# Routed expert tiles: up weights as the stationary operand, and five shared chunks ahead of the tiles

### Which function is being tuned?

```python
x = x + attention(layernorm(x))               # 16 heads of 8, rotary embedding
xf = layernorm(x).reshape(-1, 128)            # 4096 tokens
gates = sigmoid(xf @ Wg)                      # 8 experts
vals, idx = top_k(gates, 2)
vals = vals / vals.sum(axis=-1, keepdims=True)
w = zeros((T, 8)).at[arange(T)[:, None], idx].add(vals)
shared = silu(xf @ Ws1) * (xf @ Ws3) @ Ws2
h = silu(einsum('td,edf->tef', xf, We1)) * einsum('td,edf->tef', xf, We3)
routed = einsum('tef,efd,te->td', h, We2, w)
x = x + ((shared + routed) / 3).reshape(B, S, D)
```

### What was edited?

Each tile's up weights are copied by VectorE, at the address of the tile's expert, into one of three buffers (WB). From there TensorE takes them as the stationary operand in four pieces of 128 columns, with the transposed tokens as the moving one, so that the inner values come out with the inner index on the partitions. Silu and product follow in that layout, and the product is the stationary operand of the down matmuls at once; its transposes and their copy are gone. The up results have three PSUM banks instead of two and the down results two instead of one. The stored rows of tile i - 2 are taken out behind silu of tile i, where those of tile i - 3 were taken out ahead of it. The shared chunks ahead of the tiles are five, and the first of the three behind starts after the last tile's down matmuls.

```diff
-SH1 = 3
+SH1 = 5
...
-        THID = vx_flat[:, 2 * CH:2 * CH + 2 * F].rearrange("p (n f) -> p n f", n=2)
+        THID = vx_flat[:, 2 * CH:2 * CH + 3 * F].rearrange("p (n f) -> p n f", n=3)
+        WB = [vx_flat[:, at:at + 2 * F] for at in (2 * CH + 3 * F, 2 * CH + 5 * F, 2 * F)]
...
-        UP, TX, TH, TD, RM = 0, 2, 4, 6, 7
+        UP, TX, TD, RM = 0, (3, 6), 4, 7
+        NUP, NTD = 3, 2
...
             for i in range(NTILES):
                 if i + 2 < NTILES:
                     tokens_T(i + 2)
-                if i >= 3:
-                    rows_out(i - 3)
                 gated(i)
-            for i in range(NTILES - 3, NTILES):
+                if i >= 2:
+                    rows_out(i - 2)
+            for i in range(NTILES - 2, NTILES):
                 rows_out(i)
...
             def hidden(i):
 
-                if i >= 2:
-                    dve.wait_ge(th_ok, i - 1)
+                if i >= 3:
+                    dve.wait_ge(td_ok, i - 2)
                 dve.wait_ge(ts_ok, i + 1)
-                dve.tensor_tensor(THID[:, i % 2, :], TSIL[:, i % 2, :], ps[:, UP + i % 2, F:2 * F],
+                dve.tensor_tensor(THID[:, i % 3, :], TSIL[:, i % 2, :], ps[:, UP + i % NUP, F:2 * F],
                                   op=ALU.mult).then_inc(tm_ok, 1)
 
-            def hidden_T(i):
-
-                if i >= 2:
-                    dve.wait_ge(td_ok, i - 1)
-                dve.wait_ge(th_ok, i + 1)
-                dve.tensor_copy(HT[:, i % 2, :, :], ps[:, TH + i % 2, 0:FH * P].rearrange("p (f t) -> p f t", f=FH)
-                                ).then_inc(the_ok, 1)
-
+            def weights(i):
+
+                if i % SLOTS == 0:
+                    dve.wait_ge(eid_ok, i // SLOTS + 1)
+                e = dve.value_load(EID[0:1, i // SLOTS, i % SLOTS:i % SLOTS + 1], min_val=0, max_val=NE - 1)
+                if i >= 3:
+                    dve.wait_ge(tu_ok, i - 2)
+                dve.tensor_copy(WB[i % 3], up_flat[:, bass.ds((e + 1) * (2 * F), 2 * F)]).then_inc(wb_ok, 1)
...
-            for i in range(NTILES + 1):
-                if i >= 1:
-                    hidden_T(i - 1)
-                if i < NTILES:
-                    hidden(i)
+            weights(0)
+            weights(1)
+            for i in range(NTILES):
+                if i + 2 < NTILES:
+                    weights(i + 2)
+                hidden(i)
                 if i == 0:
                     route_slots(1)
...
-            def tile_up(i, e):
-
+            def tile_up(i):
+
+                pe.wait_ge(wb_ok, i + 1)
                 pe.wait_ge(txe_ok, i + 1)
-                if i >= 2:
-                    pe.wait_ge(tm_ok, i - 1)
-                mm(ps[:, UP + i % 2, :], XT[:, i % 3, :], up_flat[:, bass.ds((e + 1) * (2 * F), 2 * F)],
-                   start=True, stop=True).then_inc(tu_ok, 1)
-
-            def hidden_T(i):
+                if i >= NUP:
+                    pe.wait_ge(tm_ok, i - NUP + 1)
+                for q in range(2 * FH):
+                    last = mm(ps[:, UP + i % NUP, q * P:(q + 1) * P], WB[i % 3][:, q * P:(q + 1) * P], XT[:, i % 3, :],
+                              start=True, stop=True)
+                last.then_inc(tu_ok, 1)
+
+            def tile_down(i, e):
 
                 pe.wait_ge(tm_ok, i + 1)
-                if i >= 2:
-                    pe.wait_ge(the_ok, i - 1)
+                if i >= NTD:
+                    pe.wait_ge(tde_ok, i - NTD + 1)
                 else:
                     pe.wait_ge(yr_ok, SH1)
                 for v in range(FH):
-                    last = pe.transpose(ps[:, TH + i % 2, v * P:(v + 1) * P], THID[:, i % 2, v * P:(v + 1) * P], ident)
-                last.then_inc(th_ok, 1)
-
-            def tile_down(i, e):
-
-                pe.wait_ge(the_ok, i + 1)
-                if i:
-                    pe.wait_ge(tde_ok, i)
-                for v in range(FH):
-                    last = mm(ps[:, TD, 0:D], HT[:, i % 2, v, :], dn_flat[:, bass.ds((e + 1) * (FH * D) + v * D, D)],
-                              start=v == 0, stop=v == FH - 1)
+                    last = mm(ps[:, TD + i % NTD, 0:D], THID[:, i % 3, v * P:(v + 1) * P],
+                              dn_flat[:, bass.ds((e + 1) * (FH * D) + v * D, D)], start=v == 0, stop=v == FH - 1)
                 last.then_inc(td_ok, 1)
...
                 if i < NTILES:
-                    tile_up(i, experts[i])
+                    tile_up(i)
                     if i + 1 < NTILES:
                         experts[i + 1] = expert(i + 1)
-                elif i == NTILES:
-                    shared_up(SH1)
-                if 0 <= i - 1 < NTILES:
-                    hidden_T(i - 1)
                 if i >= 2:
                     tile_down(i - 2, experts[i - 2])
+            shared_up(SH1)
```

More of the change, by code:

```diff
@@ L117, in layer_kernel @@
         XT = tok[:, 0:3 * P].rearrange("p (n t) -> p n t", n=3)
-        HT = tok[:, 3 * P:7 * P].rearrange("p (n f t) -> p n f t", n=2, f=FH)
         YS = late[:, :].rearrange("p (n a d) -> p n a d", n=2, a=TRI)
@@ L199, in layer_kernel @@
         tu_ok = sem("tu_ok"); ts_ok = sem("ts_ok"); tm_ok = sem("tm_ok")
-        th_ok = sem("th_ok"); the_ok = sem("the_ok")
+        wb_ok = sem("wb_ok")
         td_ok = sem("td_ok"); tde_ok = sem("tde_ok")
@@ L609, in tokens_T @@
                 act.wait_ge(tx_ok, i + 1)
-                act.activation(XT[:, i % 3, :], ps[:, TX + i % 2, 0:P], ACT.Copy).then_inc(txe_ok, 1)
+                act.activation(XT[:, i % 3, :], ps[:, TX[i % 2], 0:P], ACT.Copy).then_inc(txe_ok, 1)
             def gated(i):
@@ L616, in gated @@
                 act.wait_ge(tu_ok, i + 1)
-                act.activation(TSIL[:, i % 2, :], ps[:, UP + i % 2, 0:F], ACT.Silu).then_inc(ts_ok, 1)
+                act.activation(TSIL[:, i % 2, :], ps[:, UP + i % NUP, 0:F], ACT.Silu).then_inc(ts_ok, 1)
             def rows_out(i):
@@ L624, in rows_out @@
                 act.wait_ge(td_ok, i + 1)
-                act.activation(YS[:, k % 2, i % TRI, :], ps[:, TD, 0:D], ACT.Copy).then_inc(tde_ok, 1)
+                act.activation(YS[:, k % 2, i % TRI, :], ps[:, TD + i % NTD, 0:D], ACT.Copy).then_inc(tde_ok, 1)
             for c in range(SH1):
@@ L905, in shared @@
                     if c == SH1:
-                        dve.wait_ge(th_ok, NTILES)
+                        dve.wait_ge(td_ok, NTILES)
                     dve.wait_ge(si_ok, n + 1)
@@ L932, in hidden @@
             def hidden(i):
-                if i >= 2:
-                    dve.wait_ge(th_ok, i - 1)
+                if i >= 3:
+                    dve.wait_ge(td_ok, i - 2)
                 dve.wait_ge(ts_ok, i + 1)
-                dve.tensor_tensor(THID[:, i % 2, :], TSIL[:, i % 2, :], ps[:, UP + i % 2, F:2 * F],
+                dve.tensor_tensor(THID[:, i % 3, :], TSIL[:, i % 2, :], ps[:, UP + i % NUP, F:2 * F],
                                   op=ALU.mult).then_inc(tm_ok, 1)
-            def hidden_T(i):
-                if i >= 2:
-                    dve.wait_ge(td_ok, i - 1)
-                dve.wait_ge(th_ok, i + 1)
-                dve.tensor_copy(HT[:, i % 2, :, :], ps[:, TH + i % 2, 0:FH * P].rearrange("p (f t) -> p f t", f=FH)
-                                ).then_inc(the_ok, 1)
+            def weights(i):
[5 more added lines that the diff above has]
+                dve.tensor_copy(WB[i % 3], up_flat[:, bass.ds((e + 1) * (2 * F), 2 * F)]).then_inc(wb_ok, 1)
+            dve.wait_ge(sb_ok, NB * H)
+            dve.wait_ge(wld, 16 * 2 * NEX)
             dve.wait_ge(un_ok, NB * TT)
@@ L1246, in shared_down @@
                 if SH1 <= c < SH1 + 2:
-                    pe.wait_ge(the_ok, NTILES)
+                    pe.wait_ge(tde_ok, NTILES)
                 elif c >= 2:
@@ L1264, in tokens_T @@
                     pe.wait_ge(su_ok, SH1 * FH)
-                pe.transpose(ps[:, TX + i % 2, 0:P], XS[:, k % 2, i % TRI, :], ident).then_inc(tx_ok, 1)
+                pe.transpose(ps[:, TX[i % 2], 0:P], XS[:, k % 2, i % TRI, :], ident).then_inc(tx_ok, 1)
             def expert(i):
```

### What does the profiler show before the change?

The page is one execution under the profiler, slowest core; times in us unless marked ns, Lnnn a source line. Parts: engine busy times, 40 slices in busy tenths (PEclk is TensorE's granted clock), DMA queues, the critical chain, the costliest instruction groups (busy, mean ns, idle before and its releaser), DMA issues. The chain is left out here.

```text
span 578.3 us, 11457 instructions
## 1 busy us (share of the span) xinstructions
PE 490.3 (85%) x3270; PEld 339.4 (59%) x3270; DVE 383.5 (66%) x988; ACT 287.5 (50%) x701; POOL 342.1 (59%) x535
## 2 busy tenths in 40 slices
PE   3689999999999998997995976757999999997920
PEld 2346777666767775775764643434666666664620
DVE  5588999989899997885997724415444444672451
ACT  2017676777667775774773663112545454542200
POOL 5766668786678766774680176716770077602773
PEclk9659999999999998998997996958999999998975
DMA  4612211332223326735220011112442245413232
GB/s 143 158 26 56 58 36 36 77 84 58 53 61 83 82 45 166 193 79 146 45 57 1 4 47 34 52 56 80 136 129 83 79 123 132 127 55 94 71 90 64
DMA packets 61858, 46.24 MB, mean 80 GB/s; under 512 B 7408, under 2 KB 57840, under 8 KB 61808
## 3 DMA queue, kind: packets, MB, share of 16 engines
q1 hardware_dynamic: 57712, 37.22, 25.3%
q0 software_dynamic: 4096, 8.40, 5.2%
HBM read 15.97 MB, written 16.52 MB: 56 GB/s over the span
## 5 line engine op out<-in xcount | busy, mean ns | idle before, releaser
L762 DVE TENSOR_REDUCE MX<-ps 128x2 f32<-128x512 f32 x256 | 168.4, 684 | 31.9 <-PE ps L1026 29.2
L516 ACT ACTIVATE PR<-ps 128x512 f32<-128x512 f32 x256 | 146.4, 596 | 80.1 <-PE ps L1043 78.8
L1026 PE MATMUL ps<-KZ,QK 96*128 96x512 f32 x256 | 121.0, 479 | 15.0 <-DVE MX L762 10.2
L1043 PE MATMUL ps<-QK,KZ 104*128 104x256 f32 x512 | 115.4, 310 | 8.5 <-DMA QK<-MT 7.0
L1043 PEld LDWEIGHTS ps<-QK,KZ 104*128 104x128 f32 x512 | 91.6, 194 | 41.2 <-issue 17.3
L385 POOL DMA_INDIRECT PR<-ys,SLOT x64 | 60.7, 949 | 76.2 <-issue 45.7
L416 POOL TENSOR_SCALAR KZ<-QK,cst 128x256 fp32r<-128x256 f32 x192 | 89.2, 483 | 0.0
L1278 PE MATMUL ps<-up_raw,tok 128*128 x156 | 81.8, 607 | 0.0
L368 POOL DMA_INDIRECT xs<-XN,SLOT x64 | 61.8, 966 | 33.4 <-issue 18.8
L945 DVE COPY tok<-ps 128x256 f32<-128x256 f32 x78 | 33.0, 423 | 65.3 <-PE ps L1289 62.6
L996 PE MATMUL ps<-PR,VX 128*32 128x256 f32 x1024 | 70.4, 393 | 1.3 <-ACT PR L516 0.9
(11 more groups left out here) (115 smaller groups left out, 725.7 us busy)
## 6 DMA issues: line engine op xcount, KB each, us to landing
QK<-HL SPq DMA_DIRECT2D x192, 64.0 KB, 2.1
xs<-zero SPq DMA_DIRECT2D x6, 832.0 KB, 6.5
HL<-xs SPq DMA_DIRECT2D x26, 192.0 KB, 2.6
ys<-late SPq DMA_DIRECT2D x26, 192.0 KB
up_raw<-in_w_up SPq DMA_DIRECT2D x9, 256.0 KB, 2.7
out<-X SPq DMA_DIRECT2D x8, 256.0 KB, 2.4
dn_raw<-in_w_down SPq DMA_DIRECT2D x9, 128.0 KB, 2.5
QK<-MT SPq DMA_DIRECT2D x64, 8.0 KB
```

The source lines that it names most:

```text
L516: act.activation(PR[:, h % 8, :, :], ps[:, SB + (pb + h) % 3, :].rearrange("p (a t) -> p a t", a=TT), ACT.Exp, scale=SCALE).then_inc(ex_ok, 1)
L762: dve.tensor_reduce(MX[:, qt, 2 * hp:2 * hp + 2], ps[:, SA + u % 2, :].rearrange("p (h k) -> p h k", h=2), op=ALU.max, axis=AX.X).then_inc ...
L1026: mm(ps[:, SA + u % 2, :], QK[0:KA, pa, 0, g, qt * P:(qt + 1) * P], KZ[0:KA, pa, g, j:j + 2, :], start=True, stop=True).then_inc(sa_ok, 1)
L1043: last = mm(ps[:, SB + (pb + h) % 3, kt * S:(kt + 1) * S], KZ[0:KB, pb, g, j, kt * P:(kt + 1) * P], QK[0:KB, pb, 0, g, :], start=True, sto ...
```

### How long did it take before?

| | |
|---|---|
| median of three runs | 582.22 us |
| the profiled execution's own time | 580.12 us |
| its span in the profile | 578.3 us |
| PE busy (matmul) | 490.3 us, 85% |
| DVE busy | 383.5 us, 66% |
| ACT busy | 287.5 us, 50% |
| POOL busy | 342.1 us, 59% |
| DVE reduce of 512 columns, L762 | 256 times, 684 ns each |
| up matmul of the tiles, L1278 | 81.8 us |
| down matmuls, L1298 | 48.8 us |
| transposes of inner values, L1289 | 156, 276 ns each |
| scatters, L368, and gathers, L385, on POOL | 64 and 64, 966 and 949 ns each |
| PE busy from 370 to 380 us | 1.65 us |
| PE busy from 400 to 420 us | 20.00 us, granted clock 1.00 |
| PE busy from 560 us to the end | none |

### Faster or slower?

New time over old: 0.961, so faster.

The changed kernel takes 558.94 us, the median of four runs (558.13 to 561.18), against 582.72 us before it (four runs, 578.56 to 584.53): a ratio of 0.961, with a 95% interval of 0.955 to 0.967. The profiled execution took 558.53 us and has a span of 556.7 us.

What follows compares the result with a forecast made beforehand. PE's gapless order of work was taken to bound the routed tiles. Tiles -17, end -4, start -1 and DVE give-back +2 sum to -20, from 582 to 562 us, 8 in 10 between 554 and 575.

Steps and rivals of the forecast that it cites:

- What bounds the tiles: Routed tiles, about 399 to 520 us: PE's order of work without idle time sets the pace, 1.63 us a tile before.
- The size of that term: Routed tiles on PE: only the transposes' 0.21 us falls away, 1.42 us a tile, 16 to 17 us less over 78.
- Copy and combine on DVE: DVE in the tiles: copy bounded by 0.69 us, 1.1 us a tile with the product; only eight combine tiles go over.
- the give-back: Eight tiles with four combine steps each exceed PE's pace on DVE, giving back 1 to 4 us, +2 in the sum.
- The end: After the last product: without shared work in between, the gathers that set the end start some 4 us earlier.
- The start: Before the tiles: two shared chunks moved ahead fill PE's idle 371.7 to 382.6; 1 us for the warmer start.
- The other side: Tiles while POOL issues: copies and indirect DMAs exclude each other, 1.96 us a tile, 587 us; slower overall had 0.04.
- -17, -4, -1 and +2: Terms in us: tiles without transposes -17, earlier gathers at the end -4, warmer start -1, combine tiles on DVE +2.

### Why was the prediction right?

The prediction was 562 us, from 582, and the changed kernel took 558.94 us. Its mechanism held; that the sum came so near is in part luck, as the last paragraph of this section shows.

The main cause of the gain is that each routed tile puts two float32 transposes less on TensorE, which sets the pace of the tiles alone. From the product of tile 5 to that of tile 77 the kernel before took 118.71 us and the changed one 104.17, 1.65 and 1.45 us a tile: 14.54 of the 21.60 us between the two profiled spans. With two transposes a tile put back, of a constant and with no reader, the same stretch took 119.84 us and the kernel 577.08 us against 558.94. That the inner values no longer go from PE through DVE and back is, by itself, worth nothing in the steady tiles, since that run kept the shorter chain and lost the gain of this stretch all the same.

**What bounds the tiles.** The prediction said: PE's order of work, because PE is busy without a gap and the starts of a tile's instructions add up to the tile. That held before and after. The starts in the changed kernel, 0.89, 0.45 and 0.11 us, add up to 1.45.

**The size of that term, a little too large.** The prediction kept 0.86 us for the up product in its new form and so had 1.42 us a tile and 16 to 17 us in all. The four products of 128 columns take 0.89 us, 0.11 for each of eight instructions, where the two instructions of 512 columns took 0.43 each. Over 72 tiles 14.54 us came, which at the same rate is 15.8 for all 78, an estimate. The prediction read that the down matmuls go at 0.11 us an instruction, four in 0.45 us, and yet didn't multiply for eight. The 14.54 us are made up so: the two transposes put back cost 15.67 us, the dearer up product takes some 2 us of that away (72 times 0.03), and about 1 us comes from a few tiles that before took longer than the 1.63 to 1.64 us of the others, for which no run gives a cause.
**Copy and combine on DVE, free.** The prediction bounded the copy by 0.69 us and gave back 1 to 4 us, 2 in the sum, in the tiles that also carry combine steps. The copy takes 427 ns by its median, and where the combine steps run DVE is busy 17.32 of 20 us with PE busy all 20. With the copies left out, so that every tile takes the same expert's up weights, the stretch from tile 5 to tile 77 took the same 104.17 us. So the give-back was zero. Around the combine steps DVE's products come 1.72 and 1.17 us apart in turn, while PE's tiles stay 1.45 us apart; that the buffers between the two engines bridge this is an inference. Only at the start do the copies cost: without them tile 5's product came 3.31 us earlier, and the kernel took 557.02 us, 1.92 less, which by medians of two series is hardly a difference.

**The end, larger than forecast.** The prediction saw that the shared chunk queued ahead of the last tile's transposes held up the gathers, whose 32 issues and tail set the end, and counted 4 us. Last product to first gather fell from 9.41 to 4.50 us. Putting the shared chunk's up matmuls back ahead of the last down matmuls brought 4.26 us of the 4.91 back; the remaining 0.65 lies behind the shared chunk, where before the last tile still had its transposes, their copy and the wait for the single result bank; the runs don't separate these. From the first gather on, all six kernels have 47.8 to 48.1 us.

**The start, larger too.** The prediction counted 1 us for the two chunks moved into PE's idle time. The product of tile 5 came 2.06 us earlier. With only three chunks ahead it came 2.22 us later again, and the kernel took 562.12 us. In that run PE stood idle for 10.68 us and then ran 16 instructions of a shared chunk in 3.40 us instead of 1.95. The stretches from 370 to 390 us of the kernel before, and then the one from 380 us of the kernel with three chunks ahead (us, busy us of each engine with instruction counts, PE clock, DMA share, GB/s):

```profile
370.00:380.00 10.00, 1.65 (x15) 1.46 (x14) 1.38 (x2) 0.56 (x1) 6.65 (x7) 0.75 0.17 52
380.00:390.00 10.00, 7.44 (x28) 5.55 (x29) 1.55 (x6) 1.58 (x6) 0.00 (x0) 0.57 0.21 61
```

```profile
380.00:390.00 10.00, 4.30 (x21) 4.07 (x22) 1.14 (x3) 0.72 (x3) 0.29 (x1) 0.62 0.21 62
```

From 380 to 390 us the granted clock is 0.57 and 0.62, near the lower of its two levels, and 1.00 in the changed kernel, where PE was busy all of the 10 us ahead of it. From 390 to 400 us it is 0.83 before and in the changed kernel alike, so the gain lies ahead of that. The two chunks themselves cost nothing where they went and saved nothing where they came from, since behind the tiles the gathers cover five as well as three.

**The other side.** The strongest way to a slower kernel, at 587 us, was that the copies and POOL's indirect DMAs exclude each other, so that each copy waits up to 0.95 us. The copies ran from 417 to 668 ns, median 427, so the longest was 0.24 us late, and the tiles kept their 1.45 us. The prediction's price for this was also not its own sum: 1.1 us of work on DVE and 0.95 us of waiting are 2.05 us a tile and not 1.96, which makes its slower kernel 592 us. Here is one copy that ran in its usual time inside an indirect DMA's issue, and one that was stretched, from the timeline of the changed kernel:

```profile
425.19 0.95 POOL L369 DMA_INDIRECT xs<-XN,SLOT  x1 [0.30 <-issue]
...
425.45 0.43 DVE L948 COPY VX<-up_raw 128x512 f32 x1 [0.35 <-issue]
...
426.44 0.96 POOL L369 DMA_INDIRECT xs<-XN,SLOT  x1 [0.30 <-issue]
...
427.00 0.63 DVE L948 COPY VX<-up_raw 128x512 f32 x1 [0.45 <-PE ps L1285]
```

The Trainium skill, SBUF — State Buffer, "SBUF: two separate sides", says that the loser of such a conflict is blocked for the whole instruction of the other. The copy at 425.45 started and ended within the 0.95 us of the issue, so here the issue of an indirect DMA doesn't keep DVE out for all of its length; the measurement decides.

Together: the prediction's -17, -4, -1 and +2 were in the traces -14.5, -4.9, -2.1 and 0. The sum came out right by luck in part: the term that was too large and the give-back that didn't come are of one size, 2 us or so each, and the ends brought 2 us more. The medians differ by 23.8 us, 2 more than the profiled executions, within the spread of the runs before (578.56 to 584.53).

### What carries over to other kernels?

Where PE has no gap, count the float32 instructions on its queue, at the distance from start to start of their own shape: moving one operand to the stationary side is worth what it takes off that queue, and a copy on an engine with room was free here in the steady tiles, though not at their start. Look at the order of PE's queue at the last tile of a stage: work of another chain that is put there for good use of PE delays the chain that sets the end by its full length (4.26 us here for 3.5 us of matmuls). Work that fits into an idle time of PE also pays by what runs after it at the higher clock (2.2 us here).

### What did the runs show of the hardware that was not expected?

A copy of 128x512 float32 from SBUF to SBUF takes 427 ns on VectorE, about half of the time for each element that the 128x256 product with an operand in PSUM takes (420 ns). Ahead of most of these copies the trace has 0.33 to 0.47 us of issue time, at least three quarters of the copy's own time; it is put down here to the register load and the address calculation, which no run separates from the copy. And where the tiles are in their steady state, four kernels with different work around them took the same 104.17 us for 72 tiles.
